# A post-norm decoder on one core: operands of the two tiled attentions made inside the attention's block, and the distance attention's second piece rooted after the first piece's exponentials

### What is the reference?

```python
def _L0_attn_ref(X, W_in, b_in, W_out, b_out):      # distance attention, 16 heads, 64 wide
    ...
    W = jnp.power(EPS + _cdist(Q, K), -P_POW)       # P_POW = 2, EPS = 1e-4
    W = W / (EPS + jnp.sum(W, axis=-1, keepdims=True))
    A = jnp.einsum('hbts,hbse->hbte', W, V)
    H = G * A
    ...
    return H @ W_out + b_out

# L1 attention: softmax attention with rotary queries and keys, 16 heads, 8 key heads
# last part:
    def _msa(x, w_qkv, w_proj):
        ...
        attn = jnp.einsum('bhnd,bhmd->bhnm', q, k) * (1.0 / np.sqrt(DK))
        attn = jax.nn.softmax(attn, axis=-1)
        y = jnp.einsum('bhnm,bhmd->bhnd', attn, v)
        ...
    x = x + _msa(_layernorm(x, ln1_w, ln1_b), w_qkv, w_proj)
```

### What does the change do?

In the distance attention every pair goes through root, logarithm and exponential piece by piece: both sides' first piece through all three, then both sides' second piece. The function tables change four times for a pair instead of twice. The waits of `values` and of GpSimd's `total` follow the new order. For the last pair VectorE adds the second piece's chunks into `wsum` (`finish`) where TensorE had summed half of them by matmuls, and the sums come after the values. `rotary_operands` and `plain_operands` become objects whose work runs inside the block of `tiled_attention`: the first four rotary products come first and each of the other four is followed by eight looks; the last attention's operands come first, with the looks waiting for one key group alone, and the expansions of Q and K are done on ScalarE. The last attention's weights are loaded in the block of the layer norm before it. The final maximum is one reduction on VectorE, and for the rotary attention the splitting in three parts (`parts`) moves from VectorE to GpSimd. The turn of the next pass stands in chunk 7, before the values of chunk 6, in every pass.

```diff
+        def nth(p, s, i):
+            return 4 * p + (2 * i + s) + 1
...
@@ -216,7 +220,7 @@
                 def values(p, c):
...
                 def sums(p):
                     at = room(p + 2, "sum")
-                    whole = p < LAST
-                    pe.wait_ge(s_add, added(p, 1, NT - 1 if whole else PIECE - 1))
-                    if not whole:
-                        pe.wait_ge(s_exp, 4 * p + 4)
+                    if p < LAST:
+                        pe.wait_ge(s_add, added(p, 1, NT - 1))
+                    else:
+                        pe.wait_ge(s_end, NT)
                     for h in range(2):
                         for s in range(2):
                             last = pe.matmul(PS[D0 * s:D0 * s + D0, at + h, :], ones[:, :], half(wsum[:, s, :], h),
-                                             start=True, stop=whole or not s, skip_group_check=True)
-                    for c in () if whole else range(PIECE, NT):
-                        for h in range(2):
-                            last = pe.matmul(PS[D0:P, at + h, :], ones[:, :], D[:, p % 2, 1, c, h * HALF:(h + 1) * HALF],
-                                             start=False, stop=(c == NT - 1), skip_group_check=True)
+                                             start=True, stop=True, skip_group_check=True)
                     last.then_inc(s_made, 1)
...
@@ -276,6 +274,7 @@
                             values(b - 2, PIECE + c)
                         for h in range(2 if b < PAIRS else 0):
                             distances(b, c, h)
+                sums(LAST)
                 projection(LAST)
...
+                def finish():
+                    for s in range(2):
+                        dve.wait_ge(s_exp, nth(LAST, s, 1))
+                        dve.wait_ge(s_add, added(LAST, 0, 1) - 1 + (PIECE - 1) * (s + 1))
+                        for c in range(PIECE, NT):
+                            if c > PIECE:
+                                dve.wait_ge(s_end, s * PIECE + c - PIECE)
+                            dve.tensor_tensor(wsum[:, s, :], wsum[:, s, :], D[:, LAST % 2, s, c, :], ALU.add).then_inc(s_end, 1)
                 for b in range(BODIES):
                     if b < PAIRS:
                         squares(b)
                         norms(b)
+                    if b - 2 == LAST:
+                        finish()
...
-                for p in range(PAIRS):
+                def by_piece(p):
                     for i in range(2):
                         act.wait_ge(s_taken, TURN[p, ("d", (i + 1) * PIECE - 1, 1)] + 1)
                         for s in range(2):
                             act.activation(piece(p, s, i), piece(p, s, i), ACT.Sqrt).then_inc(s_root, 1)
-                    nc.scalar.preload_act_table_set("natural_log_exp_and_others")
-                    for s in range(2):
-                        for i in range(2):
+                        nc.scalar.preload_act_table_set("natural_log_exp_and_others")
+                        if i and p == LAST:
+                            inverse(p - 1, 0)
+                            inverse(p - 1, 1)
+                        for s in range(2):
                             act.wait_ge(s_root, 4 * p + 2 * i + s + 1)
                             act.activation(piece(p, s, i), piece(p, s, i), ACT.Ln, bias=eps[:, 0:1]).then_inc(s_log, 1)
-                        if s and p:
+                        if i and 0 < p < LAST:
                             inverse(p - 1, 0)
-                        for i in range(2):
-                            act.wait_ge(s_log, 4 * p + 2 * s + i + 1)
+                        for s in range(2):
+                            act.wait_ge(s_log, nth(p, s, i))
                             act.activation(piece(p, s, i), piece(p, s, i), ACT.Exp, scale=-2.0).then_inc(s_exp, 1)
-                            if s and p and i == 0:
-                                inverse(p - 1, 1)
+                        if i and 0 < p < LAST:
+                            inverse(p - 1, 1)
+                for p in range(PAIRS):
+                    by_piece(p)
                 for step in range(2):
...
                 def total(p, s):
-                    at = added(p, s, 1) - 1
-                    pool.wait_ge(s_exp, 4 * p + 2 * s + 1)
+                    at = added(p, 0, 1) - 1 + (PIECE - 1 if p == LAST else NT - 1) * s
+                    pool.wait_ge(s_exp, nth(p, s, 0))
                     if p:
                         pool.wait_ge(s_made, TURN[p + 1, "sum"] + 1)
                     W = D[:, p % 2, s, :, :]
                     to = wsum[:, s, :]
                     pool.tensor_tensor(to, W[:, 0, :], W[:, 1, :], ALU.add).then_inc(s_add, 1)
-                    for c in range(2, PIECE if p == LAST and s else NT):
+                    for c in range(2, PIECE if p == LAST else NT):
                         if c == PIECE:
-                            pool.wait_ge(s_exp, 4 * p + 2 * s + 2)
+                            pool.wait_ge(s_exp, nth(p, s, 1))
                         pool.wait_ge(s_add, at + c - 1)
                         pool.tensor_tensor(to, to, W[:, c, :], ALU.add).then_inc(s_add, 1)
                 for p in range(PAIRS):
                     total(p, 0)
+                    if p == LAST:
+                        total(p, 1)
                     if p:
                         pool.wait_ge(s_rec, p)
                         pool.tensor_tensor(rec[:, :], rec[:, :], G[:, (p - 1) % 3, :], ALU.mult).then_inc(s_gr, 1)
-                    total(p, 1)
...
+            if early is not None:
+                @block.sync
+                def _(sp):
+                    early.early(sp)
...
+class RotaryOperands:
...
+    AHEAD = 4
+    STEPS = 2 * GROUPS - AHEAD
...
+    def product(self, pe, i):
+        PS, pre, o = self.PS, self.pre, self.ORDER[i]
+        if i == 0:
+            pe.wait_ge(pre.s_in, pre.LOADED)
+        for eo in range(2):
+            if i:
+                pe.wait_ge(self.s_ta, 2 * i - 1 + eo)
+            for h in range(2):
+                last = pe.matmul(PS[:, 2 * eo + h, :], pre.W[:, o, eo * P:(eo + 1) * P], half(self.x, h),
+                                 start=True, stop=True)
+            last.then_inc(self.s_eo, 1)
+        if i >= 2:
+            pe.wait_ge(self.s_vals, i - 1)
+        pe.matmul(PS[:, 6 + i % 2, :], self.x[:, i * P:(i + 1) * P], pre.wv[:, :], start=True, stop=True
+                  ).then_inc(self.s_prod, 1)
...
+    def tensor_first(self, pe):
+        for i in range(self.AHEAD):
+            self.product(pe, i)
+        pe.wait_ge(self.s_cast, 2)
+    def tensor(self, pe, i):
+        self.product(pe, self.AHEAD + i)
...
+    def scalar(self, act):
+        for i, o in enumerate(self.ORDER):
+            if i == NT - 2:
+                act.wait_ge(self.s_wo, 1)
+            act.wait_ge(self.s_prod, i + 1)
+            act.activation(self.V[:, i, :], self.PS[:, 6 + i % 2, :], ACT.Copy).then_inc(self.s_vals, 1)
+            act.wait_ge(self.s_sum, i + 1)
+            act.activation(self.low(o), self.result(o), ACT.Copy).then_inc(self.s_cast, 1)
+        act.wait_ge(self.s_ta, 4 * GROUPS)
+        self.early.early_scalar(act)
...
+class PlainOperands:
...
+    STEPS = 1
...
+    def early(self, sp):
+        weights = self.weights
+        sp.dma_start(self.W[:, :], weights["last_w"]).then_inc(self.s_w, 16)
+        sp.dma_start(self.rows[:, :, :], weights["last_rows"]).then_inc(self.s_w, 16)
+        sp.dma_start(self.wproj[:, :], weights["last_wo4"]).then_inc(self.s_w, 16)
+        sp.dma_start(self.sel[:, :], weights["cross_sel"]).then_inc(self.s_w, 16)
...
+    def tensor_first(self, pe):
+        PS, W, x = self.PS, self.W, self.x
+        pe.wait_ge(self.s_w, 64)
+        for o, at in ((0, 0), (1, 2)):
+            for h in range(2):
+                last = pe.matmul(PS[:, at + h, :], W[:, o * P:(o + 1) * P], half(x, h), start=True, stop=True)
+            last.then_inc(self.s_qk, 1)
+        for c in range(NT):
+            last = pe.matmul(PS[:, 6 + c // 4, (c % 4) * P:(c % 4 + 1) * P], x[:, c * P:(c + 1) * P],
+                             W[:, 2 * P:3 * P], start=True, stop=True, skip_group_check=True)
+        last.then_inc(self.s_v, 1)
+        pe.wait_ge(self.s_low, 2)
...
+    def vector_first(self, dve):
+        dve.wait_ge(self.s_set, 1)
+        dve.wait_ge(self.s_v, 1)
+        of = self.PS[:, 6:8, :].rearrange("q a (b h e) -> q (a b) h e", h=HEADS, e=D8)
+        dve.tensor_copy(self.vst[:, :, :, 0:D8], of).then_inc(self.s_vals, 1)
+        dve.wait_ge(self.s_q, 1)
...
+    def scalar(self, act):
+        PS, rows = self.PS, self.rows
+        q, k = (PS[:, at:at + 2, :].rearrange("q a b -> q (a b)") for at in (0, 2))
+        act.wait_ge(self.s_w, 64)
+        act.wait_ge(self.s_qk, 2)
+        act.activation(self.Qb[:, 0, :], q, ACT.Copy).then_inc(self.s_low, 1)
+        act.activation(self.Kb[:, 0, :], k, ACT.Copy, scale=rows[:, 0, 0:1]).then_inc(self.s_low, 1)
```

(193 more changed lines are left out.)

36 lines of the change are left out of this document (10 added, 26 removed).

### Where does the old version spend its time?

The page is one execution under the profiler, slowest core; times in us unless marked ns, Lnnn a source line. Parts: engine busy times, 40 slices in busy tenths (PEclk is TensorE's granted clock), DMA queues, the critical chain, the costliest instruction groups (busy, mean ns, idle before and its releaser), DMA issues. The chain is left out here.

```text
span 2487.4 us, 30101 instructions
## 1 busy us (share of the span) xinstructions
PE 2246.2 (90%) x12042; PEld 749.3 (30%) x12042; DVE 988.4 (40%) x1516; ACT 1618.2 (65%) x1234; POOL 473.5 (19%) x210
## 2 busy tenths in 40 slices
PE   6899999589979988898989999999999976899897
PEld 2333333144436632222211111111111111233365
DVE  5766775125441156767221111111211115787112
ACT  1999889423332222454479999999999962566433
POOL 0577765401100032555400000000000000000000
PEclk9899999889989987999989999999999996999999
DMA  1000000046643011000010010010000000000010
GB/s 41 5 9 5 5 1 1 1 153 214 210 165 141 17 27 43 1 1 1 1 44 1 1 41 1 1 42 1 1 1 1 1 1 9 1 1 1 20 34 25
DMA packets 28989, 78.93 MB, mean 32 GB/s; under 512 B 3584, under 2 KB 18832, under 8 KB 26784
## 3 DMA queue, kind: packets, MB, share of 16 engines
q1 hardware_dynamic: 15032, 30.91, 4.3%
q0 software_dynamic: 4384, 29.56, 3.4%
q10 hardware_dynamic: 9448, 16.70, 1.9%
HBM read 71.62 MB, written 5.59 MB: 31 GB/s over the span
## 5 line engine op out<-in xcount | busy, mean ns | idle before, releaser
L1672 ACT ACTIVATE crat_E<-banks 128x1536 f32<-128x1536 f32 x544 | 749.4, 1461 | 22.0 <-PE banks L1572 8.2
L1588 PE MATMUL banks<-crat_E,crat_vst 128*32 128x512 f32 x3264 | 437.2, 608 | 0.2 <-ACT crat_E L1672 0.2
L1572 PE MATMUL banks<-crat_Q,mid_arena 52*128 52x512 bf16 x1632 | 329.6, 386 | 21.3 <-ACT crat_E L1672 17.1
L1699 DVE COPY crat_vst<-all_crossV 128x96 f32<-128x96 f32 x136 | 34.3, 252 | 642.0 <-PE banks L1588 641.8
L1320 ACT ACTIVATE rotat_E<-banks 128x1024 f32<-128x1024 f32 x128 | 124.0, 1021 | 166.9 <-PE banks L1208 166.7
L427 POOL TENSOR_TENSOR dist_wsum<-dist_wsum,dist_D 128x1024 f32<-128x1024 f32 x92 | 217.3, 2362 | 8.2
L345 DVE TENSOR_SCALAR dist_D<-banks,dist_k 128x512 f32<-128x512 f32 x256 | 178.5, 747 | 52.0 <-PE banks L213 52.0
L1364 DVE TENSOR_REDUCE rotat_mx<-banks 128x1 f32<-128x512 f32 x256 | 164.1, 685 | 74.5 <-PE banks L1179 71.8
L1572 PEld LDWEIGHTS banks<-crat_Q,mid_arena 52*128 52x128 bf16 x1632 | 60.2, 93 | 443.2 <-ACT crat_E L1672 318.4
L1320 ACT ACTIVATE lastat_E<-banks 128x1024 f32<-128x1024 f32 x128 | 123.9, 1020 | 99.3 <-PE banks L1200 99.3
L1364 DVE TENSOR_REDUCE lastat_mx<-banks 128x1 f32<-128x512 f32 x256 | 164.2, 685 | 40.7 <-PE banks L1179 36.9
(11 more groups left out here) (251 smaller groups left out, 2766.5 us busy)
## 6 DMA issues: line engine op xcount, KB each, us to landing
mlp_M<-in_mask POOLq DMA_DIRECT2D x28, 800.5 KB
mid_arena<-cross_k SPq DMA_DIRECT2D x42, 204.0 KB
moe_W<-in_experts SPq DMA_DIRECT2D x16, 512.0 KB, 3.6
mid_arena<-in_rot_tables ACTq DMA_DIRECT2D x8, 1024.0 KB, 18.2
mlp_C<-in_ctx SPq DMA_DIRECT2D x17, 384.0 KB, 4.6
cross_k<-mlp_kp ACTq DMA_DIRECT2D x17, 288.0 KB, 2.3
mlp_row<-in_mask POOLq DMA_DIRECT2D x1, 3202.0 KB, 12.7
mlp_M<-in_mask POOLq DMA_DIRECT2D x1, 3202.0 KB
```

The source lines that it names most:

```text
L1572: last = pe.matmul(PS[:, 3 * (at % 2) + k, :], K[s:s + ROWS, 2 * (g % 2) + pair, c * P:(c + 1) * P], Q[s:s + ROWS, 2 * g + pair, qh * HALF ...
L1588: last = pe.matmul(PS[32 * j:32 * j + 32, 6 + ps % 2, :], vst[:, (ps * STEPS + c // 3) % 3, c % 3, j, :], E[:, at // 3 % NE, at % 3, :], s ...
L1672: act.activation(flat(E[:, at % NE, :, :]), flat(PS[:, 3 * (at % 2):3 * (at % 2) + 3, :]), ACT.Exp, scale=CROSS_SCALE).then_inc(s_e, 1)
```

### What were the times without the change?

| | |
|---|---|
| time, median of 3 runs | 2487.46 us (2482.86 to 2488.14) |
| the profiled execution's own time | 2489.26 us |
| span of its profile | 2487.4 us |
| mean granted TensorE clock, share of full speed | 0.945 |
| PE busy | 2246.2 us (90%), 12042 instructions |
| DVE busy | 988.4 us (40%), 1516 instructions |
| ACT busy | 1618.2 us (65%), 1234 instructions |
| POOL busy | 473.5 us (19%), 210 instructions |

### What happened to the run time?

Faster: a run takes 1.3% less time than it did.

The changed kernel takes 2453.43 us (median of 4 runs, 2452.78 to 2455.82), against 2485.38 us for the kernel before in the same runs (2482.86 to 2488.14). The ratio is 0.9873, with a 95% interval of 0.9856 to 0.989: 32 us faster.

What follows compares the result with a forecast made beforehand. The prediction took TensorE and VectorE to set the distance attention's 52.12 us period, with other limits in the rotary and last attention. Gains of 8 + 4 + 10 = 22 us, turns counted 0, gave 2465 us, between 2450 and 2480 us.

Steps and rivals of the forecast that it cites:

- the four terms: Gains forecast: distance attention 8 us, rotary attention 4 us, last attention 10 us, later turns with splitting on GpSimd 0.
- The later placing of the turns: Rotary passes: turns placed later, with the splitting on GpSimd, counted as 0, give or take 5 us.
- so the steady period stays: Distance attention: two added table loads a pair, about 2.6 us, fit under 52.1 us, leaving the period unchanged.
- the net gain of 8 us in the distance attention: Distance attention: 5.5 us lost once at the first pair, 13 us back at the end, net 8 us gained.
- The other two terms there: Distance attention: first pair's later sums lose 5.5 us once; the end's adds on idle VectorE and earlier inverse return 13 us.
- The rotary start: Rotary attention's start: first maxima threaded between the last four products, splitting costing about 1.5 us more; net 4 us gained.
- The last attention's start: Last attention's start: 8.70 us weight wait goes, fewer first maxima give about 6 us, about 4 lost; net 10 us.
- The strongest losing way: GpSimd's sums and splitting late, 3 us for each of eight pairs and eight passes: 48 us back, near 2513 us.

### Why was the prediction right in the sum and wrong in its terms?

I forecast 2465 us, between 2450 and 2480 us; the kernel takes 2453.4 us. The direction and the range held, but two of the four terms were wrong, and they erred in opposite ways; a third came out near its size for other reasons than mine. The distance attention was forecast to gain 8 us and lost 7.0 us; the rotary passes were forecast to give nothing and gave 30.7 us. Without that unforeseen gain the kernel would have stood near 2484 us, outside my range, so that the number fell inside it is luck.

- **"The later placing of the turns, with the splitting on GpSimd, I count as 0, give or take 5 us."** This is the step that failed most, and I gave no reason for the 0. The eight rotary passes went from 280.0 to 249.3 us, and that is the main cause of the outcome. In six of the eight passes of the kernel before, VectorE's final maximum of 128 x 16 elements took 3.83 us, because GpSimd's add of the exponentials was running; it ended within 0.04 us of that add. TensorE stood for 2.98 us for want of a free bank after five of them and for 2.62 us ahead of the turn after the sixth, and then ran for some microseconds at 1.2 GHz (granted clock 0.50). The forecast treats GpSimd and VectorE as two lanes that meet only at semaphores and does not use the small operation's own duration. The cause is shown, not only argued: with a single wait added to the kernel before, so that GpSimd's add comes after the small operations, the maximum took 0.18 us, the passes 252.0 us and the whole 2460.5 us against 2486.7 us. With the maximum and the splitting put back on VectorE in the changed kernel, the 3.83 us came back, the passes took 285.4 us, and the whole took 2492.1 us, no faster than the kernel before (2488.2 us). The change removes the hold by another way than the wait: one reduction in place of the two-input maximum, and the splitting on GpSimd. With these two alone in the kernel before, at the old place of the turn, the passes took 269.5 us; the rest came with the later turn and its lag.
- The Trainium skill says in "SBUF — State Buffer", section "Who interferes with whom", that VectorE and GpSimd share one pair of SBUF ports, that a VectorE operation in a mode that uses both ports and a GpSimd operation exclude each other for a whole instruction, as do a VectorE operation with two SBUF inputs and a GpSimd operation that reads SBUF, and that tensor_reduce never takes part on this chip. The trace agrees where it can be read against it: the two-input maximum is held, a reduction over the same data under the same add took 0.19 us, and with only the maximum turned into a reduction the next operation, a one-input TENSOR_SCALAR from f32 to bf16, was held for 3.63 us. Whether that one was in such a mode, no run here shows.
- **"Which fits under 52.1, so the steady period stays", and the net gain of 8 us in the distance attention.** It became 7.0 us slower. The two more table loads a pair, 1.28 us each, did fit. What failed was the claim that the steady period of 52.12 us stays, by the same hold: in the new order the first pieces' exponentials are ready early, so GpSimd starts adding while VectorE makes q2 for another pair, and a cast and a product grow from 0.69 and 1.28 us to 2.12 and 3.27 us. The pair came to 54.6 us. With GpSimd's adds made to wait for these two operations, the period was 52.12 us, the stretch ended 2.5 us ahead of the kernel before, and the whole took 2441.9 us; with the distance attention put back, 2444.6 us. The other two terms there were near: TensorE's first summing matmul went from 113.3 to 119.6 us, 6.3 us where I gave 5.5, and from the last pair's first roots on, 18.6 us of delay shrank to the 7.0 us, 11.6 us back where I gave 13.
- **The rotary start, 4 us forecast, 2.5 us measured.** The mechanism was right. From one product to the next took about 10.6 us (the lots of eight reductions start at 911.1, 921.8, 932.4 and 943.0 us), where I had nearly 10. My own terms, 22.1 us of maxima that no longer run alone, less four steps longer by 5.7 us each, plus 5 us, less 1.5 us, add up to about 3 us and not to 4.
- **The last attention's start, 10 us forecast, 8.2 us measured.** The size was near, the way was another. I counted 8.70 us for the weights, but those are counted from TensorE's last operation; the layer norm's output was ready only at 2062.83 us, so the first product at 2067.80 us was 4.97 us late:

```profile
2062.28 0.55 DVE L482 TENSOR_SCALAR last_normed<-lastn_d,all_cols 128x512 f32<-128x512 f32 x1
```

  After the change a new wait took part of the place: TensorE stands until the block's entry and a memset of 1.80 us on GpSimd are done, 2.59 us behind the layer norm's output. From the cross attention's last exponential to the first product only 1.0 us was gained. The other 7.4 us lie between the first product and the first look (14.84 us before, 7.46 us after): 5.2 us from the block boundary and the memset that stood between them, which I had not counted here, and 2.2 us from four matmuls fewer.
- **The strongest losing way, late sums on GpSimd, did not happen.** I had feared that GpSimd's sums, or its splitting of the maxima, would come late in every pair and pass. In the distance attention TensorE waited for GpSimd's sums once, 5.95 us in the first pair; in the pair at 391.4 us they had been ready since 388.0 us. In the rotary passes TensorE did stand ahead of the turn, but for 0.91 us five times and 0.79 us once; with the splitting on GpSimd and the old place of the turn it stood for 2.21 us five times and 3.25 us once, and the whole came to 2479.0 us only.
- What stays open: the last stretch, behind the last attention, grew by 3.6 us, with a mean granted clock of 0.94 for 0.96. It is no chance of one execution: the stretch took 166.3 to 167.1 us in the profiles of all four kernels with the new last attention and 162.8 to 164.7 us in those of the four with the old one. No run took it apart.

### What carries over to other kernels?

When an operation takes ten times what its neighbours of the same size take, look at what GpSimd does in that interval before counting anything else: a long GpSimd add on SBUF can hold a short VectorE operation (the two-input maximum, the cast and the product here, not the reduction), and the price is what waits for VectorE, here 28 us (280.0 to 252.0 us) over six holds of 3.8 us. Reorder with one wait, so that the long operation starts behind the short ones, before moving work to another engine. And when a reordering makes one engine's input ready earlier, check which operations of another engine it will now run beside.

### What was not expected of the hardware?

- VectorE's tensor_scalar with one f32 SBUF input and a bf16 output of 16 elements per partition was held for 3.63 us by GpSimd's add; a cast of 64 x 1024 from SBUF to SBUF was held from 0.69 to 2.12 us. A scalar_tensor_tensor with one PSUM and one SBUF input (at 383.27 us of the changed kernel) took 1.28 us, under GpSimd's adds that ran from 373.34 to 388.02 us: no hold there.
- The hold works both ways: two GpSimd adds of 128 x 1024 took 5.99 us beside VectorE's cast and product, and 4.80 us when made to wait until these two were done.
- How long TensorE stood and the clock behind it went together, but not strictly. The stands of 2.98 us were followed by a granted clock of 0.50 to 0.71 over the next 4.9 us, those of 2.21 us (splitting on GpSimd, old turn) by 0.50 to 0.64 over 4.1 us, and those of 0.43 us (one wait added) by 1.00. Of the changed kernel's five stands of 0.91 us, the first was followed by 0.57 and the other four by 1.00; why the first differs, no run shows. The window behind the first, in the columns of the windows above:

```profile
1018.20:1022.00 3.80, 3.80 (x20) 0.51 (x18) 1.76 (x4) 0.63 (x1) 3.09 (x1) 0.57 0.00 0
```

- A hold of 3.8 us cost about 4.7 us a held pass (28.0 / 6), though TensorE stood for 2.98 us in it: the slower clock behind the stand costs as well.
